# A two-layer Mamba-2 scan on one core: spreading products of 64 columns, exchanged halves for odd tiles, outputs made in pairs

## The chip, the core and the metric

The kernel runs on one core of one Trainium2 chip. The metric is the device time of one execution in microseconds (us), the median of three runs. One core has a tensor engine (PE; its weight loads are listed apart, as PEld), a vector engine (DVE), a scalar engine (ACT), GpSimd (POOL) and a queue that starts transfers (SP). Each engine runs its own list of instructions strictly in the order of the program and waits on semaphores for the others. Matrix products write to eight banks of PSUM, of which two are `ybank`, two `front`, two `dbank`, two `mix`.

## The reference

Eight sequences of 1024 tokens with 256 features go through two Mamba-2 layers and then through three quantised residual blocks. The change lies in the scan of the Mamba-2 layers:

```python
def step(state, inputs):
    dA_t, dt_t, x_t, B_t, C_t = inputs
    state = dA_t[:, :, None, None] * state + (dt_t[:, :, None] * x_t)[..., None] * B_t[:, None, None, :]
    y_t = jnp.einsum('bhpn,bn->bhp', state, C_t)
    return (state, y_t)
...
y = jnp.moveaxis(ys, 0, 1) + Dp[None, None, :, None] * xh
y = y.reshape(b, l, D_INNER)
y = y * _silu(z)
y = y * jax.lax.rsqrt(jnp.mean(y * y, -1, keepdims=True) + EPS) * rms_w
return y @ out_w.T
```

There are 8 heads of 64 channels and a state of 64 values for each channel.

## The kernel before

**Items.** A layer is worked off in 16 items. Item n is a chunk of 128 tokens of four sequences (the blocks b = 0 to 3). Two layers make 32 items. The recurrence over a chunk is written as matrix products. The 512 channels are four channel tiles t = 0 to 3 of 128 channels, and a tile holds two heads, an even one (partitions 0 to 63) and an odd one (64 to 127).

**One item.** `within(n, t, b)` adds what the tokens of the chunk give to each other: two float32 products `dtx` by `m`, one for each head of the tile, which fill the two halves of the partitions of `ybank[t % 2]`. `carried(n, p, t, b)` adds what the state from earlier chunks gives: two products of `state` by `cs` (C, decayed up to each token), over 64 rows each, into the same halves. A float32 product is two records in the trace. `outputs(n, p, t)` calls both for the four blocks of one tile; on its end `y_ready` tells the vector engine, whose `skip` (L1105) reads the bank, adds D times x and frees the bank (`y_skip`). GpSimd then gates the tile (L852), the scalar engine squares it (L712), and `result` (L530) projects the four tiles back to 256 features. `carry(n, b)` spreads the decay exponents of the heads over the partitions (bfloat16 products L470 with the 0/1 matrix `sel`, into `mix`), the scalar engine takes their exponential (`exp_carry`, L708), the vector engine multiplies by C (`scale_c`, L1100), which gives `cs`. `new_state` (L480) makes the chunk's addition to the state, `add_state` (L1115) adds it.

**Two items at once.** All engines have a `step` in which the work for item n stands between the front part of item n + 1: the projections `project_conv(n + 1, 0)` to `(n + 1, 4)` (L381, into `front[0]` and `front[1]` by turns), the convolution with four taps (first tap on GpSimd, L860, and then the three steps of `convolve` on the vector engine, L1072, L1075, L1078, which count `taps`), the decay sums `sum_da` (L399), `split_sums` (L1006 to L1015), `turn_cum` (L407), `project_z` (L381). The order on each engine is written out by hand in its `step`. A bank of `front` is only free for the next projection when the three vector steps on it are done: `project_conv(n + 1, i)` waits for the taps of tile i - 2, `sum_da` for those of the fourth tile, `turn_cum` for those of the fifth.

The vector engine's own order from the point where the outputs begin is: `scale_c` 2 and 3, `convolve` 2 (steps 0 and 1), `skip` 0, `finish_dt` (L998, L1000), `convolve` 2 (step 2), `convolve` 3 (three steps), `skip` 1, `split_sums`, `convolve` 4 (step 0), `skip` 2, `convolve` 4 (steps 1 and 2), `decay_operands`, `first_operands`, `add_state`, `skip` 3.

Of the kernel before, what the change touches and what calls it, by code (L numbers as in the profile page):

```python
# [25 lines left out]
BF16 = mybir.dt.bfloat16  # L26
# [4 lines left out]
P = 128  # L31
# [31 lines left out]
C_END = C_SEL + 2 * P  # L63
# [7 lines left out]
def constants():  # L71
# [6 lines left out]
    for half in range(2):  # L78
        for dup in range(2):
            for part in range(PARTS):  # L80
                for h in range(NH):
                    row = ROWS * half + PARTS * NH * dup + NH * part + h
                    c[row, C_MASK + h * P:C_MASK + (h + 1) * P] = -1 if dup else 1
                    if not dup:
                        odd = h % 2
                        at = C_SEL + P * odd + HD * odd
                        c[row, at:at + HD] = 1
# [46 lines left out]
def ends_sequence(n):  # L134
    return isinstance(n, int) and n % ITEMS >= ITEMS - GROUPS

# [38 lines left out]
def mamba_layers(nc, x, h, out, w):  # L175

    with ExitStack() as ctx:
# [15 lines left out]
        identb, mask, sel = sb("identb", [P, P], BF16), sb("mask", [P, NH, P], BF16), sb("sel", [P, 2, P], BF16)  # L193
# [140 lines left out]
        def _(pe):  # L334
# [118 lines left out]
            def turn_b(n, p):  # L453
                pe.wait_ge(dtx_done, NB * n + 3)
# [4 lines left out]
            def carry(n, b):  # L459

                if b == 0:
                    pe.wait_ge(dtx_done, NB * n + 4)
                elif b == 1:
                    pe.wait_ge(bt_done, n + 1)
                else:
                    pe.wait_ge(cs_done, NB * n + b - 1)
                rows = slice(ROWS * (b % 2), ROWS * (b % 2) + ROWS)
                moving = dmov[rows, b // 2, :, :].rearrange("r (t o) i -> r t o i", o=2)
                for odd in range(2):
                    last = nc.tensor.matmul(mix[b % 2][:, :], sel[rows, odd, :], moving[:, :, odd, :], start=odd == 0, stop=odd == 1)  # L470
                last.then_inc(ec_ready, 1)

            def new_state(n, s):
# [3 lines left out]
                for b in (2 * s, 2 * s + 1):  # L477
                    values = wx[:, b, :, :].rearrange("p (t o) d -> p t o d", o=2)
                    for odd in range(2):
                        last = nc.tensor.matmul(mix[s][HD * odd:HD * odd + HD, (b % 2) * T * HD:(b % 2 + 1) * T * HD],  # L480
                                                bt[:, b, :], values[:, :, odd, :], start=True, stop=True)
# [15 lines left out]
            def outputs(n, p, t):  # L497
                if t == 0:
# [4 lines left out]
                wait(pe, y_skip, T * n + t - 1)  # L503
                if t == 0:
# [4 lines left out]
                else:  # L509
                    for b in range(NB):  # L510
# [1292 lines left out]
```

## Time and profile before

| | |
|---|---|
| median of three runs (lowest to highest) | 1979.9 us (1978.9 to 1980.2) |
| span of the profiled execution | 1980.0 us |
| busy: PE, DVE, ACT, POOL | 92%, 78%, 64%, 60% |
| items | 32, of which 31 are followed by another |
| time from one item's `turn_cum` to the next's | 43.9 us |
| the quantised blocks at the end | about 480 us |

The profiled execution's span and the median are the same within 0.1 us, so times of the trace can be set against the median as they stand. Rows of a timeline give start, length, engine, line, operation, what it writes and reads, the array tile (rows * columns), the shape, and how often it stands in a row; in brackets the idle time before it and who ended it. The ends of products are modelled, so the distance from one start to the next start is the better measure of what a group of products takes.

### The profile page before, as it was taken

To read this page: it belongs to the slowest core of one execution; us is meant where nothing else is said; L and a number is where in the kernel's file an instruction comes from. 1 tells how busy PE (TensorE), PEld (TensorE's weight loads), DVE (VectorE), ACT (ScalarE), POOL (GpSimd) and SP (SyncE) were. 2 spreads that over 40 slices of the span, in tenths; PEclk is the share of its full clock that TensorE was granted. 3 is DMA by queue.
4 is the path that set the end of the run, shared out by engine and by line. 5 is a ranking of instruction groups with operands and counts; after the bars stand their busy time and mean duration, and the time that the engine had idled before them with its cause. 6 is when DMAs were issued, how large, how long until landed. Compare 5 with 4: busy or idle time off the path is not lost. (4 is left out here: it accounts for less than half of the span.)

```text
span 1980.0 us, 36525 instructions
## 1 busy us (share of the span) xinstructions
PE 1819.1 (92%) x12544; PEld 1380.2 (70%) x12544; DVE 1534.9 (78%) x3311; ACT 1260.0 (64%) x2221; POOL 1189.5 (60%) x1032
## 2 busy tenths in 40 slices
PE   5899999999999999999999999999974798988898
PEld 4577776777777777677777776777753677777776
DVE  4777888878778877777777777777635799999986
ACT  3677767776777666777677767777720455555554
POOL 2566666667666655555555555555540687868785
PEclk8899999999999989999999999999985899999999
DMA  4011111111111101111111111110005202012001
GB/s 141 22 39 38 39 48 58 37 42 37 37 37 37 48 28 49 59 39 44 37 37 37 37 48 58 37 42 26 28 11 148 86 1 95 34 41 89 33 12 43
DMA packets 87271, 91.96 MB, mean 46 GB/s; under 512 B 4928, under 2 KB 82448, under 8 KB 87184
## 3 DMA queue, kind: packets, MB, share of 16 engines
q1 hardware_dynamic: 79360, 79.46, 12.4%
q10 hardware_dynamic: 7824, 11.37, 2.3%
q8 instruction: 51, 0.84, 0.2%
q14 instruction: 36, 0.29, 0.0%
HBM read 57.26 MB, written 25.17 MB: 42 GB/s over the span
## 5 line engine op out<-in xcount | busy, mean ns | idle before, releaser
L860 POOL TENSOR_TENSOR L_xc<-L_xpad,L_vec 128x512 f32<-128x512 f32 x160 | 166.2, 1039 | 420.6 <-ACT L_xpad L659 401.3
L381 PE MATMUL L_front<-L_uhi,L_whi 128*128 128x512 f32 x576 | 247.2, 429 | 10.7 <-DVE L_xc L1078 7.3
L530 PE MATMUL L_mix<-L_wo,L_yg 128*128 128x256 f32 x1024 | 238.8, 387 | 3.2 <-POOL L_yg L852 3.2
L381 PE MATMUL L_front<-L_uhi,L_wlo 128*128 128x512 f32 x576 | 229.7, 399 | 0.0
L381 PE MATMUL L_front<-L_ulo,L_whi 128*128 128x512 f32 x576 | 229.7, 399 | 0.0
L1090 DVE TENSOR_TENSOR L_m<-L_dbank,L_gm 128x512 f32<-128x512 f32 x256 | 175.4, 685 | 69.6 <-ACT L_dbank L699 69.1
L530 PEld LDWEIGHTS L_mix<-L_wo,L_yg 128*128 128x128 f32 x1024 | 192.1, 193 | 35.0 <-issue 7.2
L852 POOL TENSOR_TENSOR L_yg<-L_yg,L_sz 128x512 f32<-128x512 f32 x128 | 164.3, 1284 | 85.9 <-DVE L_yg L1105 85.9
L659 ACT ACTIVATE L_xpad<-L_front,L_pbias 128x512 f32<-128x512 f32 x160 | 108.8, 681 | 131.8 <-PE L_front L381 130.9
L697 ACT ACTIVATE L_dbank<-L_dbank 128x512 f32<-128x512 f32 x256 | 148.8, 581 | 46.7 <-PE L_dbank L437 46.6
L1619 POOL TENSOR_TENSOR M_alo<-M_hT,M_ahi 128x512 fp32r<-128x512 f32 x96 | 125.6, 1312 | 75.1 <-DVE M_ahi L1681 75.1
L487 PE MATMUL L_ybank<-L_m,L_dtx 128*64 128x128 f32 x2048 | 161.3, 284 | 5.5 <-DVE L_m L1090 5.4
L493 PE MATMUL L_ybank<-L_cs,L_state 64*64 64x128 f32 x2048 | 161.7, 282 | 0.0
L837 POOL TENSOR_TENSOR L_sq<-L_sq 128x512 f32<-128x512 f32 x96 | 122.0, 1270 | 55.6 <-ACT L_sq L712 52.5
L699 ACT ACTIVATE L_dbank<-L_dbank 128x512 f32<-128x512 f32 x256 | 149.0, 582 | 7.5
L712 ACT ACTIVATE L_sq<-L_yg 128x512 f32<-128x512 f32 x128 | 80.0, 625 | 110.7 <-POOL L_yg L852 110.7
L487 PEld LDWEIGHTS L_ybank<-L_m,L_dtx 128*64 128x64 f32 x2048 | 111.8, 137 | 53.2 <-issue 42.6
L381 PEld LDWEIGHTS L_front<-L_uhi,L_whi 128*128 128x128 f32 x576 | 109.9, 191 | 54.7 <-DVE L_xc L1078 24.5
L1570 ACT ACTIVATE M_g<-M_lin,M_beta,M_gamma 128x512 f32<-128x512 f32 x96 | 73.9, 770 | 110.5 <-PE M_lin L1505 110.5
L869 POOL TENSOR_TENSOR L_wx<-L_dtx,L_decay 128x512 f32<-128x512 f32 x128 | 132.3, 1045 | 7.9 <-DVE L_dtx L1095 7.9
L1626 POOL TENSOR_TENSOR M_alo<-M_g,M_ahi 128x512 fp32r<-128x512 f32 x96 | 134.5, 1421 | 4.2 <-ACT M_ahi L1578 4.1
L493 PEld LDWEIGHTS L_ybank<-L_cs,L_state 64*64 64x64 f32 x2048 | 107.0, 133 | 39.0 <-issue 39.0
(174 smaller groups left out, 4912.5 us busy)
## 6 DMA issues: line engine op xcount, KB each, us to landing
h<-L_hres SPq DMA_DIRECT2D x32, 512.0 KB, 3.0
L_hin<-in_x SPq DMA_DIRECT2D x16, 512.0 KB, 4.6
L_hres<-in_x SPq DMA_DIRECT2D x16, 512.0 KB, 3.8
L_cc<-L_xc ACTq DMA_DIRECT2D x64, 128.0 KB, 2.3
L_hin<-h SPq DMA_DIRECT2D x16, 512.0 KB, 4.7
L_hres<-h SPq DMA_DIRECT2D x16, 512.0 KB, 3.8
M_hin<-h SPq DMA_DIRECT2D x16, 512.0 KB, 6.4
M_xin<-in_x SPq DMA_DIRECT2D x16, 512.0 KB, 6.7
```

The lines of the kernel that those rows point to most:

```text
L381: last = nc.tensor.matmul(to[:, :], ww[:, kd, tile * P:(tile + 1) * P], a[:, kd, :], start=i == 0, stop=i == len(passes) - 1)
L487: nc.tensor.matmul(ybank[t % 2][half, b * P:(b + 1) * P], dtx[:, b, 2 * t + odd, :], m[:, b, 2 * t + odd, :], start=b == 0, stop=False, sk ...
L493: made = nc.tensor.matmul(ybank[t % 2][half, b * P:(b + 1) * P], state[p][half, b, t, :], cs[half, b, t, :], start=False, stop=True, skip_ ...
L530: last = nc.tensor.matmul(mix[1 - s][:, (b % 2) * DM:(b % 2 + 1) * DM], yg[:, t, b * P:(b + 1) * P], wo[layer][:, t, :], start=t == 0, sto ...
L697: nc.scalar.activation(dbank[q % 2][:, :], dbank[q % 2][:, :], ACT.Abs).then_inc(d_abs, 1)
L699: nc.scalar.activation(dbank[q % 2][:, :], dbank[q % 2][:, :], ACT.Exp, scale=-1.0).then_inc(d_exp, 1)
L852: nc.gpsimd.tensor_tensor(yg[:, t, :], yg[:, t, :], sz[:, t, :], ALU.mult).then_inc(y_gated, 1)
L860: nc.gpsimd.tensor_tensor(xc[p][:, q, :].rearrange("p (b i) -> p b i", b=NB), xpad[:, q, :, 0:P], vector(layer, "conv_w", q * TAPS, 1).uns ...
L869: nc.gpsimd.tensor_tensor(wx[:, b, :, :], dtx[:, b, :, :], decay[p][:, b, :].unsqueeze(2).broadcast_to([P, NH, HD]), ALU.mult).then_inc(wx ...
L1090: nc.vector.tensor_tensor(m[:, b, 4 * half:4 * half + 4, :], dbank[half][:, :].rearrange("p (h i) -> p h i", i=P), gm[:, b, :].unsqueeze(1 ...
L1619: nc.gpsimd.tensor_tensor(alo[u][:, kd, :], hT[u][:, kd, :], ahi[u][:, kd, :].bitcast(F32), ALU.subtract).then_inc(h_lo, 1)
L1626: nc.gpsimd.tensor_tensor(alo[u][:, kd, :], g[u][:, kd, :], ahi[u][:, kd, :].bitcast(F32), ALU.subtract).then_inc(g_lo, 1)
```

## The change

`sel` becomes one matrix of 64 columns for all heads, and `carry` makes two products of 64 columns, each into one half of the partitions of `mix` and each of its own, in place of two products of 128 columns that add up. `on_half` gives the heads 0, 3, 4, 7 to the lower half and 1, 2, 5, 6 to the upper: for odd channel tiles the two halves of `cs`, `state`, `sdec` and `sdecay` are exchanged. `carried` reads them accordingly: for odd tiles the output half and the row half differ. `outputs` now makes two tiles (a pair) in one call: first all `within` of both, then `carried` by turns for the two tiles; both counts of `y_ready` come at its end. In the tensor engine's `step`, `outputs(n, p, 0)` makes tiles 0 and 1 in place of tiles 0, 1, 2, and `outputs(n, p, 1)` tiles 2 and 3 in place of tile 3. `turn_b` waits for one more `scale_x` and the first `carry` no longer does. The wait for the cleared halo moves from the clearing to the next reader. The vector engine's order is otherwise what it was.

```diff
-                    if not dup:
-                        odd = h % 2
-                        at = C_SEL + P * odd + HD * odd
-                        c[row, at:at + HD] = 1
+                    c[row, C_SEL:C_SEL + HD] = 1 - dup
...
+def on_half(half):
+    return slice(1, 3) if half else slice(0, 4, 3)
...
             def turn_b(n, p):
-                pe.wait_ge(dtx_done, NB * n + 3)
+                pe.wait_ge(dtx_done, NB * n + 4)
...
             def carry(n, b):
-                if b == 0:
-                    pe.wait_ge(dtx_done, NB * n + 4)
-                elif b == 1:
+                pe.wait_ge(consts_ready, 3)
+                if b == 1:
                     pe.wait_ge(bt_done, n + 1)
...
-                moving = dmov[rows, b // 2, :, :].rearrange("r (t o) i -> r t o i", o=2)
-                for odd in range(2):
-                    last = nc.tensor.matmul(mix[b % 2][:, :], sel[rows, odd, :], moving[:, :, odd, :], start=odd == 0, stop=odd == 1)
+                moving = dmov[rows, b // 2, :, :].rearrange("r (k f) i -> r k f i", f=4)
+                for half in range(2):
+                    last = nc.tensor.matmul(mix[b % 2][HD * half:HD * half + HD, :], sel[rows, :], moving[:, :, on_half(half), :],
+                                            start=True, stop=True)
...
             def carried(n, p, t, b):
...
-                    made = nc.tensor.matmul(ybank[t % 2][half, b * P:(b + 1) * P], state[p][half, b, t, :], cs[half, b, t, :],
+                    rows = slice(HD, 2 * HD) if (odd + t) % 2 else slice(0, HD)
+                    made = nc.tensor.matmul(ybank[t % 2][half, b * P:(b + 1) * P], state[p][rows, b, t, :], cs[rows, b, t, :],
...
-            def outputs(n, p, t):
+            def outputs(n, p, pair):
+                first, second = 2 * pair, 2 * pair + 1
...
-                wait(pe, y_skip, T * n + t - 1)
-                if t == 0:
+                for t in (first, second):
+                    wait(pe, y_skip, T * n + t - 1)
                     for b in range(NB):
-                        pe.wait_ge(cs_done, NB * n + b + 1)
+                        if t == 0:
+                            pe.wait_ge(cs_done, NB * n + b + 1)
                         within(n, t, b)
-                        last = carried(n, p, t, b)
-                else:
-                    for b in range(NB):
-                        within(n, t, b)
-                    for b in range(NB):
-                        last = carried(n, p, t, b)
-                last.then_inc(y_ready, 1)
+                for b in range(NB):
+                    last_first = carried(n, p, first, b)
+                    last_second = carried(n, p, second, b)
+                last_first.then_inc(y_ready, 1)
+                last_second.then_inc(y_ready, 1)
...
                 outputs(n, p, 0)
-                outputs(n, p, 1)
-                outputs(n, p, 2)
...
                 new_state(n, 0)
                 new_state(n, 1)
-                outputs(n, p, 3)
+                outputs(n, p, 1)
```

How the tensor engine's order moves. From the start of the outputs to the next projection (`project_conv(n + 1, 4)`), with the semaphores waited for; here L487 is `within`, L493 `carried`, L381 the projection. Before:

```order
L487 MATMUL L_ybank<-L_m,L_dtx 64x128 [waits L_cs_done]
L487 MATMUL L_ybank<-L_m,L_dtx 64x128
L493 MATMUL L_ybank<-L_cs,L_state 64x128 x2
L487 MATMUL L_ybank<-L_m,L_dtx 64x128 [waits L_y_skip]
L487 MATMUL L_ybank<-L_m,L_dtx 64x128 x7
L493 MATMUL L_ybank<-L_cs,L_state 64x128 x8
L487 MATMUL L_ybank<-L_m,L_dtx 64x128 [waits L_y_skip]
L487 MATMUL L_ybank<-L_m,L_dtx 64x128 x7
L493 MATMUL L_ybank<-L_cs,L_state 64x128 x8
L381 MATMUL L_front<-L_uhi,L_whi 128x512 [waits L_taps]
```

And of the changed kernel, where L489 is `within`, L496 `carried` and L383 the projection:

```order
L489 MATMUL L_ybank<-L_m,L_dtx 64x128 [waits L_cs_done]
L489 MATMUL L_ybank<-L_m,L_dtx 64x128
L489 MATMUL L_ybank<-L_m,L_dtx 64x128 [waits L_y_skip]
L489 MATMUL L_ybank<-L_m,L_dtx 64x128 x7
L496 MATMUL L_ybank<-L_cs,L_state 64x128 x16
L383 MATMUL L_front<-L_uhi,L_whi 128x512 [waits L_taps]
```

The third tile's products have left the place between the first `skip` and the projection, and `carried` stands behind all of `within`. The second place is from the new state (L480, then L482) to `turn_cum` (L407, then L409). Before:

```order
L480 MATMUL L_mix<-L_wx,L_bt 64x256 [waits L_bt_done,L_wx_done,L_cs_done]
L480 MATMUL L_mix<-L_wx,L_bt 64x256 x3
L487 MATMUL L_ybank<-L_m,L_dtx 64x128 [waits L_y_skip]
L487 MATMUL L_ybank<-L_m,L_dtx 64x128 x7
L493 MATMUL L_ybank<-L_cs,L_state 64x128 x8
L407 MATMUL L_front<-L_identb,L_cum 128x128 [waits L_split,L_taps]
```

And of the changed kernel:

```order
L482 MATMUL L_mix<-L_wx,L_bt 64x256 [waits L_bt_done,L_wx_done,L_cs_done]
L482 MATMUL L_mix<-L_wx,L_bt 64x256 x3
L489 MATMUL L_ybank<-L_m,L_dtx 64x128 [waits L_y_skip]
L489 MATMUL L_ybank<-L_m,L_dtx 64x128 x7
L489 MATMUL L_ybank<-L_m,L_dtx 64x128 [waits L_y_skip]
L489 MATMUL L_ybank<-L_m,L_dtx 64x128 x7
L496 MATMUL L_ybank<-L_cs,L_state 64x128 x16
L409 MATMUL L_front<-L_identb,L_cum 128x128 [waits L_split,L_taps]
```

The third tile's products now stand here, between the new state and `turn_cum`. The vector engine's row of instructions at both places is the same in both kernels; of before, from the first `skip` (L1105) to the third:

```order
L1105 SCALAR_TENSOR_TENSOR L_yg<-L_xc,L_vec,L_ybank 128x512 [waits L_y_ready]
L998 SCALAR_TENSOR_TENSOR L_dtv<-L_dtraw,L_dtln 128x32 [waits L_dt_ln]
L1000 TENSOR_TENSOR L_da<-L_dtv,L_aneg 128x32 [waits L_dt_done]
L1078 SCALAR_TENSOR_TENSOR L_xc<-L_xpad,L_vec,L_front 128x512 [waits L_taps]
...
L1072 SCALAR_TENSOR_TENSOR L_front<-L_front,L_vec,L_xc 128x512 [waits L_tap0]
L1105 SCALAR_TENSOR_TENSOR L_yg<-L_xc,L_vec,L_ybank 128x512 [waits L_y_ready]
L1075 SCALAR_TENSOR_TENSOR L_front<-L_xpad,L_vec,L_front 128x512 [waits L_taps]
L1078 SCALAR_TENSOR_TENSOR L_xc<-L_xpad,L_vec,L_front 128x512 [waits L_taps]
```

Nothing moved on this engine. Its instructions count `taps` behind each `skip`.

## Rows read from the trace of the kernel before

**Rows 1.** The page: span, and granted clock of PE in 40 slices, in tenths.

```profile
span 1980.0 us, 36525 instructions
...
PEclk8899999999999989999999999999985899999999
```

**Rows 2.** Stretches: length, busy us of PE, PEld, DVE, ACT, POOL, granted clock, DMA.

```profile
447.84:491.74 43.90, 42.89 (x309) 31.47 (x309) 34.87 (x71) 31.52 (x56) 29.14 (x25) 1.00 0.14 42
942.50:986.40 43.90, 42.88 (x308) 31.48 (x308) 33.76 (x69) 31.49 (x57) 24.15 (x21) 1.00 0.14 42
```

**Rows 3.** Waits of the tensor engine over the whole span: us, times, longest.

```profile
PE L_front L407 <- DVE L_xc L1078: 24.3, 32, 3.8
```

**Rows 4.** The same stretches view, between two `turn_cum`: stretch bound by DVE.

```profile
462.50:477.80 15.30, 15.15 (x77) 10.56 (x75) 14.87 (x36) 9.79 (x18) 5.26 (x5) 1.00 0.32 103
```

**Rows 5.** Timeline of PE, one item, from `carry` to the next `turn_cum`.

```profile
473.88 1.23 PE L470 MATMUL L_mix<-L_dmov,L_sel 64*128 64x512 bf16 x4
...
475.42 0.50 PE L381 MATMUL L_front<-L_uhi,L_whi 128*128 128x512 f32 x1
...
477.01 0.81 PE L470 MATMUL L_mix<-L_dmov,L_sel 64*128 64x512 bf16 x4
478.00 0.44 PE L487 MATMUL L_ybank<-L_m,L_dtx 128*64 128x128 f32 x4 [0.17 <-DVE L_m L1090]
...
480.94 1.09 PE L487 MATMUL L_ybank<-L_m,L_dtx 128*64 128x128 f32 x16
...
482.98 1.09 PE L487 MATMUL L_ybank<-L_m,L_dtx 128*64 128x128 f32 x16
...
485.03 0.50 PE L381 MATMUL L_front<-L_uhi,L_whi 128*128 128x512 f32 x1
...
486.53 0.53 PE L399 MATMUL L_front<-L_da,L_kept 128*128 128x32 f32 x4
...
488.99 1.04 PE L487 MATMUL L_ybank<-L_m,L_dtx 128*64 128x128 f32 x16
...
491.74 0.28 PE L407 MATMUL L_front<-L_identb,L_cum 128*128 128x128 bf16 x2 [0.69 <-DVE L_xc L1078]
```

**Rows 6.** Timeline of DVE in the same item.

```profile
478.26 1.29 DVE L1100 TENSOR_TENSOR L_cs<-L_mix,L_cc 128x512 f32<-128x512 f32 x2 [0.50 <-ACT L_mix L708]
...
481.06 0.75 DVE L1105 SCALAR_TENSOR_TENSOR L_yg<-L_xc,L_vec,L_ybank 128x512 f32<-128x512 f32 x1
...
482.54 0.74 DVE L1078 SCALAR_TENSOR_TENSOR L_xc<-L_xpad,L_vec,L_front 128x512 f32<-128x512 f32 x1
...
484.77 0.75 DVE L1078 SCALAR_TENSOR_TENSOR L_xc<-L_xpad,L_vec,L_front 128x512 f32<-128x512 f32 x1
...
489.42 0.74 DVE L1105 SCALAR_TENSOR_TENSOR L_yg<-L_xc,L_vec,L_ybank 128x512 f32<-128x512 f32 x1
...
490.86 0.75 DVE L1078 SCALAR_TENSOR_TENSOR L_xc<-L_xpad,L_vec,L_front 128x512 f32<-128x512 f32 x1
```

**Rows 7.** Timeline of PE: products over one row half and all columns (scores).

```profile
454.15 1.05 PE L425 MATMUL L_ybank<-L_cc,L_xc 64*128 64x128 f32 x8
```

**Rows 8.** Stretches: the full clock with idle time, near the end.

```profile
1647.90:1651.30 3.40, 1.88 (x17) 1.83 (x17) 2.98 (x7) 1.48 (x3) 2.92 (x4) 1.00 0.01 2
```

**Rows 9.** Stretches: places at which the granted clock fell to 0.50.

```profile
40.20:43.60 3.40, 1.64 (x7) 1.05 (x6) 3.12 (x5) 0.69 (x1) 1.04 (x1) 1.00 0.00 0
43.60:47.00 3.40, 1.72 (x7) 1.36 (x6) 1.65 (x6) 3.05 (x5) 1.04 (x1) 0.50 0.00 0
...
1439.70:1443.10 3.40, 2.36 (x7) 1.54 (x8) 2.17 (x4) 0.67 (x2) 2.32 (x2) 0.50 0.02 5
```

**Rows 10.** Timeline of PE: products at the lower clock; an idle time.

```profile
38.95 0.63 PE L381 MATMUL L_front<-L_uhi,L_whi 128*128 128x512 f32 x1
39.37 0.63 PE L381 MATMUL L_front<-L_ulo,L_whi 128*128 128x512 f32 x1
...
1440.74 1.09 PE L450 MATMUL L_mix<-L_kept,L_xc 128*128 128x128 f32 x4 [2.35 <-DVE L_hres L1131]
```

More of the change, by code:

```diff
@@ L62 @@
 C_SEL = C_MASK + NH * P
-C_END = C_SEL + 2 * P
+C_END = C_SEL + HD
 VECTORS = {"ln_w": KD, "ln_b": KD, "rms_w": T, "conv_w": QCONV * TAPS, "conv_b": QCONV, "dt_bias": NH, "A_log": NH, "D": T}
@@ L192, in mamba_layers @@
         col = kept[:, C_COL:C_COL + 4]
-        identb, mask, sel = sb("identb", [P, P], BF16), sb("mask", [P, NH, P], BF16), sb("sel", [P, 2, P], BF16)
+        identb, mask, sel = sb("identb", [P, P], BF16), sb("mask", [P, NH, P], BF16), sb("sel", [P, HD], BF16)
         ones, power = sb("ones", [P, P]), sb("power", [P, NB])
@@ L477, in new_state @@
                 for b in (2 * s, 2 * s + 1):
[L478 to L481, printed above, removed]
+                    values = wx[:, b, :, :].rearrange("p (k f) d -> p k f d", f=4)
+                    for half in range(2):
+                        last = nc.tensor.matmul(mix[s][HD * half:HD * half + HD, (b % 2) * T * HD:(b % 2 + 1) * T * HD],
+                                                bt[:, b, :], values[:, :, on_half(half), :], start=True, stop=True)
                 last.then_inc(st_ready, 1)
@@ L492, in carried @@
                     half = slice(HD * odd, HD * odd + HD)
-                    made = nc.tensor.matmul(ybank[t % 2][half, b * P:(b + 1) * P], state[p][half, b, t, :], cs[half, b, t, :],
+                    rows = slice(HD, 2 * HD) if (odd + t) % 2 else slice(0, HD)
+                    made = nc.tensor.matmul(ybank[t % 2][half, b * P:(b + 1) * P], state[p][rows, b, t, :], cs[rows, b, t, :],
                                             start=False, stop=True, skip_group_check=True)
                 return made
-            def outputs(n, p, t):
-                if t == 0:
+            def outputs(n, p, pair):
+                first, second = 2 * pair, 2 * pair + 1
+                if pair == 0:
                     pe.wait_ge(m_done, 8 * n + 8)
@@ L684, in exp_sums @@
                 nc.scalar.activation(decay[p][:, :, :], sums[:, 1, :, :], ACT.Exp).then_inc(decay_done, 1)
-                for odd in range(2):
-                    half = slice(HD * odd, HD * odd + HD)
-                    nc.scalar.activation(sdecay[p][half, :, :], sums[half, 2, :, :].rearrange("p b (t o) -> p b t o", o=2)[:, :, :, odd],
+                for half in range(2):
+                    rows = slice(HD * half, HD * half + HD)
+                    nc.scalar.activation(sdecay[p][rows, :, :].rearrange("p b (k s) -> p b k s", s=2),
+                                         sums[rows, 2, :, :].rearrange("p b (k f) -> p b k f", f=4)[:, :, :, on_half(half)],
                                          ACT.Exp).then_inc(decay_done, 1)
@@ L982, in round_constants @@
                 nc.vector.tensor_copy(mask[:, :, :], staged[:, 0:NH * P].rearrange("p (h i) -> p h i", h=NH)).then_inc(consts_ready, 1)
-                nc.vector.tensor_copy(sel[:, :, :], staged[:, NH * P:NH * P + 2 * P].rearrange("p (o m) -> p o m", o=2)).then_inc(consts_ready, 1)
+                nc.vector.tensor_copy(sel[:, :], staged[:, NH * P:NH * P + HD]).then_inc(consts_ready, 1)
             def rest_u(n, kd):
@@ L1052, in set_halo @@
                     dve.wait_ge(cleared, 1)
+                elif isinstance(n, int) and n % ITEMS < GROUPS:
+                    dve.wait_ge(halo_cleared, (n // ITEMS - 1) * GROUPS + g + 1)
                 nc.vector.tensor_copy(xpad[:, :, :, 0:HALO].rearrange("p q b i -> p (q b) i"),
@@ L1059, in clear_halo @@
                 nc.vector.memset(halo[g][:, :, :, :], 0.0).then_inc(halo_cleared, 1)
-                dve.wait_ge(halo_cleared, n // ITEMS * GROUPS + g + 1)
             def convolve(n, layer, p, i, step):
```

3 lines of the change are left out of this document (1 added, 2 removed).

## Prediction

> **What bounds the kernel now.** The page shows the tensor engine (PE) at its full clock through nearly all of the scan, the first 29 of the 40 slices [rows 1]. Then I read the stretches of two single items: one lasts 43.9 us in either layer, and PE is busy for 42.9 of them [rows 2]. So in the scan PE's row of work is the time, less about 1 us an item. The list of PE's waits says what that 1 us is: before `turn_cum` it waits for the vector engine's last tap in all 32 items [rows 3]. This is the warning of this profile: PE is full, but at three places it starts only when the vector engine (DVE) lets it. One is a long stretch: from 462.5 to 477.8 DVE is busy for 14.9 of 15.3 us [rows 4], and `project_conv(n + 1, 3)` starts at 475.42, 1.54 us after the first spreading products at 473.88, though those and the decay product between them need less than that [rows 5]. The others are the first product of the outputs (0.17 us idle) and `turn_cum` (0.69 us idle) [rows 5]. The timelines of PE and DVE side by side [rows 5, 6] then give the time of each part of the change. I use the item that ends at 491.74, since the item of the second layer has the same length and PE time.
>
> **What a group of products costs.** Sixteen records of one kind take 1.02 us from start to next start (480.94 to 482.98 holds two such groups); the first tile, where `within` and `carried` change places every four records, takes 2.94 us for 32 records, 0.37 for four [rows 5]. With a cost e for each change of kind and r for each record, 16r + e = 1.02 and 4r + e = 0.37, so r = 0.054 and e = 0.15 us. At r = 0.054 two array tiles work side by side: the scores' eight records over one row half and all columns last 1.05 us, as long as sixteen of 64 columns [rows 5, 7].
>
> **The change, part by part.**
>
> (1) `carried` of a pair uses all four 64 x 64 tiles of the array by turns. No row shows four at once. The two bounds are 16r + e = 1.02 us for a pair's 32 records (four at once) and 32r + e = 1.88 us (still two at once). I take 1.02, the nearer case: columns shared by two row halves and rows shared by two column halves each run side by side already. The second is L487 [rows 5]; the first is `carry(2)` with `carry(3)`, four records in 0.81 us where the same four with a wait between them need 1.23 [rows 5]. The difference, 0.86 us a pair, stays open for the range.
> The scores' row also bears on what two row halves may do in one bank: `carried` now writes both halves of one bank from different row halves and its sixteen records take no longer than the sixteen of `within`, which have no row halves. The Trainium skill ("TensorEngine Tiling (Array Packing)", Restrictions and Gotchas) says that different row tiles cannot access the same PSUM bank at the same time. By that rule a pair's 32 records would run one after the other, at the scores' 0.12 us each 3.9 us, an estimate that would add 31 x 2 x 2.9 = 180 us to the sum; the trace does not agree with the rule.
>
> (2) `outputs(n, p, 0)`. Its first blocks start at 478.00 as before, since that waits for DVE's `weigh`. `within` for blocks 2 and 3 waits for `scale_c` 2 and 3, which end at 479.55 [rows 6]. The two spreading products for block 2 now take the two column halves at once, so the exponential starts about one product (0.2 us) earlier, and so does `scale_c`: 479.35. PE goes on at 479.43 with 4 + 16 records of `within` (20r + e = 1.23) and `carried` (1.02), and is done at 481.68. On PE that is a gain: tiles 0 and 1 were done at 482.98.
>
> (3) But `skip` 0 could start at 481.06 before, 0.12 us after its tile's last product; now at 481.8, 0.7 us later. Behind it in DVE's order stand `finish_dt` and the last tap of tile 2, which ends at 483.28 [rows 6], now 483.98. `project_conv(n + 1, 4)` needs that tap (PE follows a tap after 0.05 us): 484.03. Before, the 2.05 us of tile 2's outputs covered this; now PE stands idle from 481.68 to 484.03, 2.35 us. The projection takes 1.50 (485.03 to 486.53). `sum_da` needs DVE's next three taps, which ended at 485.52, now 486.22: PE starts it at 486.28, 0.25 us **earlier** than before, after another 0.75 us idle.
>
> (4) `outputs(n, p, 1)` starts 0.25 earlier than 488.99, so at 488.74, and makes two tiles: 32r + e = 1.88 and 1.02, done at 491.65. `skip` 2 waits for that: 491.77 instead of 489.42, 2.35 us later. Behind it stand the last two taps of tile 4 (2.19 us from the start of `skip` 2 to the end of the last tap), and for them waits `turn_cum`: 494.09 instead of 491.74. PE is idle for 2.45 us before it.
>
> (5) Work further on keeps its distance to `turn_cum`: the four projections, scores, `result`, and then DVE's full stretch of rows 4 follow from it. `gate` 2 comes sooner relative to it. The spreading products of blocks 0 and 1 get shorter by two products, 0.45 us, but `project_conv(n + 1, 3)` waits for DVE in any case: worth nothing. `turn_b` starts some 0.1 us later, hidden by the same wait. `new_state` and the exponentials have the same number of instructions. The halo waits act at the change of layers: nothing.
>
> The sum without the clock: **+2.35 us an item**, times 31 items that have a next one, +73 us: 1980 + 73 = 2053 us. The last item has no taps behind its skips; I count it as unchanged.
>
> (6) **The clock.** PE would now stand idle for 2.35 and 2.45 us in each item, and for 0.75 between. What rows show: a stretch with 1.52 us of idle time kept the full clock, 2.4 GHz [rows 8]; after a stretch with 1.76 us idle it fell to 1.2 GHz (at 43.6), and in an idle time of 2.35 us it fell again (at 1439.7) [rows 9, 10]. The new idle times are on the side on which it fell. The lower clock lasted 3.4 us or more each time; a product of 512 columns then takes 0.42 us instead of 0.23 [rows 10, 5], so 3.4 us lose about 1.55. I estimate one and a half falls an item (both idle times can cause one, neither does always, and part of the lower clock falls on waiting): 1.5 x 1.55 = 2.3 us, times 31 = +72 us. Bounds: none, 0; two in each item with double length, 31 x 2 x 2.3 = +143.
>
> Forecast: 2053 + 72 = **2125 us**.
>
> **Rivals.**
> A, the clock holds in the scan: 2053 us. For it: idle times of 0.7 us never mattered there. Against: rows 9.
> B, `carried` stays at two tiles at once. Then `skip` 0 and with it `turn_cum` come 0.86 us later, and the second pair adds 0.86: 31 x 1.72 = +53, so 2178 us with the clock falling, 2106 with it held. For it: no row shows four at once.
> C, faster: the bound is PE's own work, and DVE makes good its lateness. PE's outputs take 4.98 (tiles 0, 1) + 2 x 2.04 = 9.06 us before and would take 3.68 + 2.90 = 6.58; with 0.45 in `carry` that is 2.93 less: 31 x 2.93 = -91, 1889 us. It decides from the point where the new idle times of PE (2.35 + 0.75 + 2.45 us, less the 0.7 of before) stay under 2.9 us together, that is where a pair's last product and the tap that PE needs next are under 1.2 us apart; the rows have 2.2 to 2.4, of which 0.75 is `skip` itself. I see no room for it.
> D, the gains and the waits cancel, through taps that overtake: 1980.
>
> **How the numbers follow.** Clock falls, four tiles: 0.58 (2085 to 2165). A: 0.17. B: 0.16 (most of it between 2106 and 2190). C and cases between it and no change: 0.05. D: 0.02. Remainder: slower, but by under 60 us, 0.02. The range from 2045 to 2185 takes in A, the forecast with its own bounds for the clock but the worst, and most of B. A measurement of this kernel tells 0.2% (4 us) from no change. Faster 0.05, same 0.02, slower 0.93.
>
> **What would show it.** In the changed profile: PE idle 2.3 us before the fifth `project_conv` (released by L1081), 0.7 before `sum_da`, 2.4 before `turn_cum`; DVE idle before `skip` 0 (0.7) and `skip` 2 (some 2.5), released by L496; 32 records of `carried` in about 1.0 us (1.9 under B); `turn_cum` to `turn_cum` 46.3 us where the clock is full and about 48.6 on average; the row of the granted clock with 7 to 9 in the scan. It is wrong if PE's idle time before `turn_cum` stays under 1 us, which would mean that the third `skip` does not hold the taps back.

## The result and the profile after

| | before | after |
|---|---|---|
| median (lowest to highest), us | 1980.05 (1978.9 to 1981.7) | 2098.79 (2097.2 to 2101.1) |
| ratio to before | 1 | 1.0599 [1.0584, 1.0614] |
| span of the profiled execution | 1980.0 | 2096.1 |
| one item with the full clock, us | 43.9 | 45.9 (from experiment 3) |
| mean of 28 items (without the first, the last and the one at the change of layer) | 43.9 | 47.8 |

The change makes the kernel 6.0% slower. The 31 times from one `turn_cum` to the next add up to 1375.6 us before and 1498.0 after, which is 122.4 us more. The rest of the span (above all the last item and the quantised blocks) is 6.3 us shorter. So all of the loss is in the items. No item of after ran at the full clock from end to end; the 45.9 us are measured in experiment 3, which has the order of after and the full clock.

The page of after: span, busy time of PE, and the granted clock in tenths. Held against [rows 1], the row of the clock hardly differs in the scan.

```profile
span 2096.1 us, 36619 instructions
...
PE 1798.3 (86%) x12544; PEld 1380.0 (66%) x12544; DVE 1513.5 (72%) x3311; ACT 1256.4 (60%) x2221; POOL 1190.1 (57%) x1032
...
PEclk8899999999999998999999999999997699999999
```

But tenths are coarse, and a 9 is anything from 0.90. The stretches view over the same 1290 us of the scan gives the mean granted clock, the last value but two: first the kernel before, then after.

```profile
60.00:1350.00 1290.00, 1255.43 (x8958) 920.23 (x8958) 1004.45 (x2046) 921.22 (x1634) 772.79 (x652) 0.99 0.14 41
```

```profile
60.00:1350.00 1290.00, 1141.24 (x8280) 848.02 (x8280) 909.54 (x1896) 845.13 (x1506) 717.90 (x605) 0.94 0.13 38
```

Three items of after in a row, in the same view. None has the full clock, against 1.00 in [rows 2].

```profile
386.57:433.23 46.66, 41.47 (x309) 31.07 (x309) 33.81 (x71) 31.40 (x57) 29.21 (x25) 0.96 0.14 39
433.23:481.24 48.01, 42.83 (x308) 32.20 (x309) 33.84 (x71) 31.39 (x57) 29.22 (x25) 0.93 0.12 38
481.24:529.93 48.69, 43.20 (x309) 31.62 (x309) 33.80 (x71) 31.40 (x57) 29.20 (x25) 0.93 0.12 38
```

The waits of PE in after, over the whole span. The first line answers to [rows 3], where it was 24.3 us. The second (before `project_conv`) has no counterpart of any size in before.

```profile
PE L_front L409 <- DVE L_xc L1081: 76.5, 32, 3.8
PE L_front L383 <- DVE L_xc L1081: 64.1, 33, 4.5
```

The timeline of PE in the item that begins at 386.57, to be held against [rows 5]. Both pairs, both idle times, and the lower clock are in it.

```profile
418.20 1.31 PE L489 MATMUL L_ybank<-L_m,L_dtx 128*64 128x128 f32 x20 [0.16 <-DVE L_cs L1103]
419.44 1.10 PE L496 MATMUL L_ybank<-L_cs,L_state 64*64 64x128 f32 x32
422.38 0.57 PE L383 MATMUL L_front<-L_uhi,L_whi 128*128 128x512 f32 x1 [1.84 <-DVE L_xc L1081]
422.75 0.63 PE L383 MATMUL L_front<-L_ulo,L_whi 128*128 128x512 f32 x1
423.18 0.63 PE L383 MATMUL L_front<-L_uhi,L_wlo 128*128 128x512 f32 x1
...
427.91 1.92 PE L489 MATMUL L_ybank<-L_m,L_dtx 128*64 128x128 f32 x32
429.76 1.10 PE L496 MATMUL L_ybank<-L_cs,L_state 64*64 64x128 f32 x32
433.23 0.39 PE L409 MATMUL L_front<-L_identb,L_cum 128*128 128x128 bf16 x2 [2.37 <-DVE L_xc L1081]
```

The 32 records of `carried` take 1.10 us where sixteen took 1.09. Then PE stands idle for 1.84 us. The products behind it start 0.43 us apart instead of 0.23, which is the lower of the two levels of the clock, 1.2 GHz. The stretch from 422.67 confirms it (granted clock 0.50, with PE busy throughout):

```profile
422.67:426.08 3.41, 3.41 (x12) 2.77 (x11) 2.49 (x4) 3.41 (x7) 2.84 (x3) 0.50 0.36 77
```

The vector engine in the same item, against [rows 6]. It now waits for a pair's last product at both skips, and the last taps (L1081) stand behind.

```profile
420.58 0.75 DVE L1108 SCALAR_TENSOR_TENSOR L_yg<-L_xc,L_vec,L_ybank 128x512 f32<-128x512 f32 x1 [0.98 <-PE L_ybank L496]
421.24 0.18 DVE L1000 SCALAR_TENSOR_TENSOR L_dtv<-L_dtraw,L_dtln 128x32 f32<-128x32 f32 x1
...
421.58 0.75 DVE L1081 SCALAR_TENSOR_TENSOR L_xc<-L_xpad,L_vec,L_front 128x512 f32<-128x512 f32 x1
...
430.90 0.75 DVE L1108 SCALAR_TENSOR_TENSOR L_yg<-L_xc,L_vec,L_ybank 128x512 f32<-128x512 f32 x1 [2.53 <-PE L_ybank L496]
...
432.35 0.75 DVE L1081 SCALAR_TENSOR_TENSOR L_xc<-L_xpad,L_vec,L_front 128x512 f32<-128x512 f32 x1
```

### The profile page after: what moved, and what is told of

It is laid out like the page before. It is cut to its first block and busy times, and to the rows that moved or that the text cites. A ratio compares the mean times of both kernels' runs of the same rounds, so it can differ in the third digit from the quotient of the medians.

```text
span 2096.1 us, 36619 instructions
## 1 busy us (share of the span) xinstructions
PE 1798.3 (86%) x12544; PEld 1380.0 (66%) x12544; DVE 1513.5 (72%) x3311; ACT 1256.4 (60%) x2221; POOL 1190.1 (57%) x1032
## 5 line engine op out<-in xcount | busy, mean ns | idle before, releaser
L383 PE MATMUL L_front<-L_uhi,L_whi 128*128 128x512 f32 x576 | 264.1, 459 | 66.5 <-DVE L_xc L1081 64.1
L383 PE MATMUL L_front<-L_uhi,L_wlo 128*128 128x512 f32 x576 | 246.6, 428 | 0.0
L383 PE MATMUL L_front<-L_ulo,L_whi 128*128 128x512 f32 x576 | 245.7, 427 | 0.0
L1108 DVE SCALAR_TENSOR_TENSOR L_yg<-L_xc,L_vec,L_ybank 128x512 f32<-128x512 f32 x128 | 94.7, 740 | 133.3 <-PE L_ybank L496 133.3
L383 PEld LDWEIGHTS L_front<-L_uhi,L_whi 128*128 128x128 f32 x576 | 118.8, 206 | 108.3 <-DVE L_xc L1081 79.7
L489 PE MATMUL L_ybank<-L_m,L_dtx 128*64 128x128 f32 x2048 | 142.4, 283 | 19.8 <-DVE L_cs L1103 9.8
L489 PEld LDWEIGHTS L_ybank<-L_m,L_dtx 128*64 128x64 f32 x2048 | 117.8, 141 | 51.0 <-DVE L_cs L1103 26.2
L695 ACT ACTIVATE L_sz<-L_front,L_pbias 128x512 f32<-128x512 f32 x128 | 88.2, 689 | 91.3 <-PE L_front L383 88.6
L383 PEld LDWEIGHTS L_front<-L_uhi,L_wlo 128*128 128x128 f32 x576 | 119.5, 208 | 29.2
```

The costliest lines, as they stand in the source:

```text
L383: last = nc.tensor.matmul(to[:, :], ww[:, kd, tile * P:(tile + 1) * P], a[:, kd, :], start=i == 0, stop=i == len(passes) - 1)
L489: nc.tensor.matmul(ybank[t % 2][half, b * P:(b + 1) * P], dtx[:, b, 2 * t + odd, :], m[:, b, 2 * t + odd, :], start=b == 0, stop=False, sk ...
```

## The experiments

Each kernel was run beside the kernel before; the ratios are to that, with their 95% intervals. "Item" is the time from one `turn_cum` to the next.

**1. All of the change but the pairs.** The column matrix, the exchanged halves and the moved waits of the change, with the outputs made tile by tile as before:

```diff
-            def outputs(n, p, pair):
-                first, second = 2 * pair, 2 * pair + 1
+            def outputs(n, p, t):
...
-                for b in range(NB):
-                    last_first = carried(n, p, first, b)
-                    last_second = carried(n, p, second, b)
```

> The changed kernel with its spreading products of 64 columns and its exchanged halves, but with the outputs made tile by tile in the places of the kernel before. Theory (the loss comes from where the pair's outputs stand and from the clock that falls in the waits): 1980 us within 3, since the two spreading products saved lie in front of a projection that waits for the vector engine anyway, and the clock stays full. Rival (the spreading products, or reading the exchanged halves, cost something themselves): above 1985 us. Rival (the tensor engine's work alone sets the end): about 1966 us (0.45 us an item less).

Measured: 1977.75, ratio 0.9994 [0.9984, 1.0004]; item 43.86. These parts cost and save nothing, as expected. The whole loss comes with the outputs in pairs, at the places where the pairs stand.

**2. The pairs without the exchanged halves.** The kernel before with the new `outputs` alone, so a pair's `carried` can use only two array tiles at once:

```diff
+                for b in range(NB):
+                    last_first = carried(n, p, first, b)
+                    last_second = carried(n, p, second, b)
...
-                outputs(n, p, 1)
-                outputs(n, p, 2)
```

> The kernel before with one part of the change: the outputs in pairs at the new places, with the old spreading products and without exchanged halves, so that only two array tiles can work at once in the carried products. Theory: a pair's 32 carried records take 1.9 us instead of 1.1, and both waits on the vector engine move by that: a clean item of 45.9 + 2 x 0.85 + 0.2 = 47.8 us, in all about 2155 us (2130 to 2180) with the clock falling as often as in the changed kernel. Rival (four tiles at once save nothing): the changed kernel's 2099 us.

Measured: 2103.87, ratio 1.0628 [1.0600, 1.0656]. The forecast of 2155 was a miss. Timeline of PE in its item that begins at 388.02, then two of its items as stretches:

```profile
422.58 1.96 PE L493 MATMUL L_ybank<-L_cs,L_state 64*64 64x128 f32 x32
426.17 0.50 PE L381 MATMUL L_front<-L_uhi,L_whi 128*128 128x512 f32 x1 [1.62 <-DVE L_xc L1076]
...
436.94 0.28 PE L407 MATMUL L_front<-L_identb,L_cum 128*128 128x128 bf16 x2 [2.16 <-DVE L_xc L1076]
```

```profile
340.63:388.02 47.39, 42.18 (x308) 31.53 (x309) 33.96 (x71) 31.52 (x57) 29.22 (x25) 1.00 0.13 39
388.02:436.94 48.92, 43.72 (x308) 32.74 (x309) 33.82 (x71) 31.51 (x57) 29.22 (x25) 0.97 0.12 38
```

The 32 records take 1.96 us, against 1.10 in after. So four array tiles do run at once in after, and both ends of step (1) are seen: about 1.9 and about 1.0. Both pairs together cost this kernel 1.46 us an item (47.39 against the 45.93 of experiment 3). The miss is in the clock: with idle times of 1.62 and 2.16 us it fell only in every third or fourth item. In the 28 items counted above there are 8 falls, all of them at the wait of 2.16 us and none at that of 1.62; in after there are 38. So the full use of the array, which saves 31 x 1.46 = 45 us, gave only 5 us in the end, because after loses more to the clock.

**3. The same waits, filled.** After, with products into a free bank that nobody reads, where PE would stand idle:

```diff
                 outputs(n, p, 0)
                 if more:
+                    fill(8)
                     project_conv(n + 1, 4)
...
                 outputs(n, p, 1)
                 if more:
+                    fill(10)
```

> The changed kernel with 8 and 10 products of 512 columns more in each item, which nobody reads, in the tensor engine's two long waits (before the fifth projection and before turn_cum); they go to a bank that is free there. No order on any other engine changes. Theory (a part of the loss is the clock, which falls because of the waits and costs some 60 us): the granted clock stays full in the scan, every item takes the 45.9 us of the changed kernel's items without a fall, 2040 us (2030 to 2055), though the tensor engine has 4 us more work in an item. Rival (the falls cost nothing of their own, or come from something else): 2095 us or more. Bound from the other side: if the fillers delay what follows, some 0.2 us an item, 6 us.

Measured: 2040.49, ratio 1.0300 [1.0283, 1.0317]. One item of it:

```profile
375.87:421.80 45.93, 43.94 (x325) 31.40 (x327) 33.90 (x71) 31.37 (x57) 29.17 (x25) 1.00 0.13 40
```

No order is changed here, the vector engine still waits at both skips (0.98 and 2.08 us), and 58.3 us are gone: that is what the clock costs in after. The items last 45.9 us at the full clock. The other 60 us of after's 119 are what the waits add beyond the work that PE saves.

**4. The third skip behind the last taps.** After, with one line moved on the vector engine:

```diff
-                skip(n, layer, p, 2)
                 if more:
                     convolve(n + 1, layer1, 1 - p, 4, 1)
                     convolve(n + 1, layer1, 1 - p, 4, 2)
+                skip(n, layer, p, 2)
```

> The changed kernel with one instruction moved on the vector engine: the third skip stands behind the last two taps of the fifth convolution. Theory: the tensor engine no longer waits before turn_cum (2.4 us idle now), a clean item is 43.4 us, and one place of idle time is left in which the clock may fall: 1985 us (1965 to 2005). Rival (the loss is in the products, or further on): above 2080 us.

Measured: 2060.53, ratio 1.0423 [1.0401, 1.0445]: about a third of the gain that was named (38 us of 114). The wait before `turn_cum` is gone, but an item without a fall lasts 44.8 us and not 43.4. The scalar engine, and PE beside it, show why:

```profile
423.55 0.63 ACT L714 ACTIVATE L_sq<-L_yg 128x512 f32<-128x512 f32 x1 [5.98 <-POOL L_yg L854]
424.09 0.71 ACT L673 ACTIVATE L_xc<-L_xc,L_cbias 128x512 f32<-128x512 f32 x1
424.71 0.67 ACT L695 ACTIVATE L_sz<-L_front,L_pbias 128x512 f32<-128x512 f32 x1
```

```profile
425.42 0.50 PE L383 MATMUL L_front<-L_uhi,L_whi 128*128 128x512 f32 x1 [0.93 <-ACT L_sz L695]
```

The later skip makes gate 2 on GpSimd later. Square 2 waits 5.98 us for it on the scalar engine. Behind it stands the first `silu_z`, the activation of the gates, which reads the bank that the third `project_z` needs; so that waits too. A wait had moved to another engine. In two items of three the clock also still fell, behind the idle time of 1.83 us before `project_conv(n + 1, 4)`.

**5. Experiment 4 with square 2 behind the second `silu_z`.**

```diff
                 square(n, 1)
-                square(n, 2)
                 if more:
                     silu_conv(n + 1, layer1, 1 - p, 3)
                     silu_z(n + 1, layer1, 0)
                     keep_halo(n + 1, 1 - p)
                     silu_z(n + 1, layer1, 1)
+                square(n, 2)
```

> The run with the third skip late (2060.5 us), with the scalar engine's square of the third tile moved behind the second gate activation (silu_z 1). New theory for that run's miss: the loss moved to the scalar engine, where the square of tile 2 waits for the gated tile and holds silu_z 0 and with it project_z 2 back by 1.3 us. Then the square sums come at 12.3 us after turn_cum again (13.6 in that run) and a clean item takes 43.5 us (44.8 there): 2020 us (2000 to 2040), the rest being falls of the clock after the one wait left. Rival (the decay operands behind the late skip are what is late): no change, 2060.

Measured: 2034.50, ratio 1.0271 [1.0254, 1.0288]. In the second layer an item without a fall lasts 43.55 us, as the theory says. In the first it stays at 44.8. So there is one more holder in the first layer.

**6. Both skips late.** Experiment 4, and skip 0 behind the last tap of tile 2:

```diff
-                skip(n, layer, p, 0)
                 if more:
-                    finish_dt(n + 1, layer1, 1 - p)
                     convolve(n + 1, layer1, 1 - p, 2, 2)
+                skip(n, layer, p, 0)
+                if more:
+                    finish_dt(n + 1, layer1, 1 - p)
```

> As the run before, and the first skip moved behind the last tap of the third convolution as well. Theory: the projection no longer waits for the pair's outputs, but the sum of the decays still waits for three taps (about 1.7 us idle): a clean item of 42.7 us, 1945 us (1930 to 1975, more if the clock falls there), faster than both kernels. Rival (the tensor engine's waits only change places, because the vector engine is the bound): no better than the run before.

Measured: 2001.73, ratio 1.0113 [1.0091, 1.0135]. The forecast of 1945 was a miss, and so was its item of 42.7 us: it lasts 44.2. The wait before `project_conv` is gone, and 1.84 us now stand before `sum_da`, since skip 0, `finish_dt` and the taps of tile 3 follow on DVE. That much was expected (1.7). What the forecast left out is the wait of PE for the first `silu_z`, known from experiment 4; it is still there, in all 31 items:

```profile
402.98 0.63 PE L401 MATMUL L_front<-L_da,L_kept 128*128 128x32 f32 x4 [1.84 <-DVE L_xc L1081]
```

```profile
PE L_front L383 <- ACT L_sz L695: 23.0, 31, 0.9
```

**7. Experiment 6 with square 2 late**, by the same edit as in experiment 5:

> The run with both skips late (2001.7 us) with the same move on the scalar engine. Theory: a clean item of 42.9 us in place of 44.2: 1960 us (1950 to 1975), so faster than both kernels. Rival (decay operands): 2000.

Measured: 2003.55, ratio 1.0115 [1.0098, 1.0131]. No gain, where 1960 was named: a miss. But the late square did what it was moved for. The wait of 23.0 us above is gone, and two other things have taken its place. In the first layer PE now waits before `turn_u` (L343, the turning of the inputs of item n + 2) for the last `silu_z`, 15 times:

```profile
PE L_front L343 <- ACT L_sz L695: 14.3, 15, 1.1
```

In the second layer no such wait follows, but the clock falls. In its 14 inner items there are 14 falls, where experiment 6 has 4. One of these items, then one of experiment 6 with the full clock:

```profile
1045.10:1089.62 44.52, 41.71 (x312) 30.44 (x308) 34.15 (x69) 31.16 (x56) 24.14 (x21) 0.96 0.14 41
```

```profile
1133.07:1177.20 44.13, 40.34 (x308) 29.71 (x309) 34.04 (x70) 31.15 (x56) 24.17 (x21) 1.00 0.13 42
```

PE is busy for 1.37 us longer, which is the lower clock. Without it the item would last some 43.2 us, an estimate from these two rows; that is what experiment 8 measures for the second layer.

**8. The products put where PE waits.** Experiment 7, with `within` of tile 2 between `project_conv` and `sum_da`, and with one wait for all four `cs` ahead of the last `within` of tile 1, in place of a wait ahead of each `within` of tile 0 (`within` doesn't read `cs`):

```diff
                 outputs(n, p, 0)
                 if more:
                     project_conv(n + 1, 4)
+                tile_within(n, 2)
+                if more:
                     sum_da(n + 1)
...
+                    if decayed and b == NB - 1:
+                        pe.wait_ge(cs_done, NB * n + NB)
```

> As the run before, and on the tensor engine: the products within the chunk no longer wait for the decayed C (the wait stands ahead of the carried ones), and those of the third tile stand between the fifth projection and the sum of the decays, where it waited. Theory: another 1.1 us an item, 41.8 us: 1920 us (1905 to 1945). Rival (the vector engine's taps then set the end of the stretch): within 10 us of the run before.

Measured: 1973.95, ratio 0.9963 [0.9949, 0.9978]. This is faster than both kernels, if only by 0.4% against before; the 1920 was a miss. Items last 44.2 us in the first layer and 43.2 in the second, with the full clock. GpSimd and the vector engine in the item that begins at 363.54, and the waits of PE, give two causes:

```profile
404.23 1.04 POOL L868 TENSOR_TENSOR L_xc<-L_xpad,L_vec 128x512 f32<-128x512 f32 x1 [0.75 <-ACT L_xpad L665]
...
408.37 1.29 POOL L860 TENSOR_TENSOR L_yg<-L_yg,L_sz 128x512 f32<-128x512 f32 x1 [0.91 <-DVE L_yg L1114]
409.63 2.34 POOL L851 TENSOR_TENSOR L_hres<-L_hres,L_mean 128x1024 f32<-128x1024 f32 x1
412.05 1.90 POOL L854 TENSOR_TENSOR L_hres<-L_hres,L_rstd 128x1024 f32<-128x1024 f32 x1
413.90 1.26 POOL L860 TENSOR_TENSOR L_yg<-L_yg,L_sz 128x512 f32<-128x512 f32 x1
```

```profile
405.30 0.76 DVE L1081 SCALAR_TENSOR_TENSOR L_front<-L_front,L_vec,L_xc 128x512 f32<-128x512 f32 x1 [1.30 <-POOL L_xc L868]
```

```profile
PE L_front L409 <- DVE L_xc L1087: 47.3, 31, 3.8
...
PE L_front L343 <- ACT L_sz L700: 13.6, 15, 1.1
```

One: between gates 2 and 3 (L860) GpSimd normalises the residual for 4.3 us, in the first layer only. The last `silu_z` waits for gate 3, and PE for that, 15 times. Two: the fifth tile's first tap (L868) comes late, DVE waits 1.30 us for it and PE 1.5 us before `turn_cum`.

**9, 10, 11. The first cause (9), both (10), the second alone (11).** The residual's normalisation in two parts, around the gates:

```diff
+                if next_layer == 0:
+                    norm_residual(n + 1, c + p, 1 - p)
                 gate(n, 2)
-                if next_layer == 0:
-                    norm_residual(n + 1, c + p, 1 - p)
                 gate(n, 3)
                 add_squares(n, 1)
                 add_squares(n, 2)
+                if next_layer == 0:
+                    scale_residual(n + 1, 1 - p)
```

And the fifth tile's first tap earlier, on GpSimd and, with `raw_conv`, which writes the `xpad` that the tap reads, on the scalar engine:

```diff
+                    silu_conv(n + 1, layer1, 1 - p, 1)
+                    raw_conv(n + 1, layer1, 1 - p, 4)
                 if more2:
                     norm(n + 2, p)
...
+                    first_tap(n + 1, layer1, 1 - p, 4)
+                gate(n, 0)
                 gate(n, 1)
```

> The paired kernel with its vector order and its tensor order changed (e6_paired_reordered), and on GpSimd the residual's normalisation (L851, 2.3 us, and L854, 1.9 us, in the items of the first layer only) taken apart: the subtraction ahead of gate 2, where GpSimd waits anyway, the multiplication behind the second sum of squares. Theory (the first layer's items last 44.2 us and the second's 43.2 because these two stand between gate 2 and gate 3, so that the fourth silu of z and with it turn_u come late): items of the first layer 43.3, PE's wait before turn_u (0.9 us) gone, 15 x 0.9 = 14 us less, 1960. Rival (the first layer's 1 us comes from somewhere else): 1974 as before.

> e9_split_residual, and the fifth tile's first tap earlier: on the scalar engine raw_conv(n + 1, 4) ahead of the four norms, on GpSimd first_tap(n + 1, 4) ahead of gate 0. In e6_paired_reordered DVE waits 1.30 us for this tap and PE 1.48 us before turn_cum. Theory (turn_cum is held by that chain alone): up to 1.3 us an item in both layers, 31 x 1.3 = 40 us less than e9_split_residual, 1920 if e9_split_residual gives 1960; items 42.0. Rival (something else ends the wait soon after, e.g. the scores' chain or gate 0, which is now 1 us later and with it the squares): within 10 us of e9_split_residual.

> e6_paired_reordered with the fifth tile's first tap earlier alone, without the split of the residual's normalisation. Theory: 1974 - 40 = 1934 if the two changes don't touch each other; if gate 3 behind the residual still sets the first layer's length, only the second layer gains: 1974 - 20 = 1954.

Measured: 1957.68 for the first alone (0.9880 [0.9863, 0.9896]), 1935.49 for the second alone (0.9766 [0.9750, 0.9782]), and **1917.41 for both (0.9676 [0.9660, 0.9692])**. All three are within 3 us of what the theory gives (for the second alone 1934, if the two don't touch each other). One item of each kernel, in the order of experiments 8, 9 and 10:

```profile
363.54:407.77 44.23, 40.02 (x309) 29.86 (x309) 34.00 (x72) 31.11 (x57) 29.28 (x24) 1.00 0.14 41
```

```profile
356.00:399.23 43.23, 39.90 (x309) 29.77 (x309) 33.65 (x72) 31.16 (x57) 29.23 (x25) 1.00 0.15 42
```

```profile
387.78:429.61 41.83, 39.86 (x309) 29.75 (x309) 34.23 (x72) 31.28 (x57) 29.15 (x25) 1.00 0.15 44
```

In the last of them nothing stands before `turn_cum` (timeline of PE):

```profile
428.41 1.10 PE L496 MATMUL L_ybank<-L_cs,L_state 64*64 64x128 f32 x32
429.61 0.28 PE L409 MATMUL L_front<-L_identb,L_cum 128*128 128x128 bf16 x2
```

PE is busy for 39.86 us an item, 3.03 less than in before [rows 2], and 2.07 of these have become time. What did not is idle time of PE, 1.97 us an item where before has 1.01; the largest parts are 0.71 us before `project_conv(n + 1, 4)` and 0.55 before `sum_da`.

**12. The earlier tap on the kernel before.** The edit of the fifth tile's first tap and nothing of the change:

> The kernel before with the same move of the fifth tile's first tap and nothing else. There turn_cum waits 0.7 us an item. Theory: that wait comes from the vector engine's own order (the taps of the fifth tile stand behind skip 2), not from GpSimd's tap, so nothing or a little: 1970 to 1980. If it is the tap, 31 x 0.7 = 22 us less: 1958.

Measured: 1989.27, ratio 1.0042 [1.0026, 1.0059]. Slower by 8 us and 9 us above what was expected; items of the first layer last 44.5 us. The 40 us that this edit gives in experiment 10 (1957.7 to 1917.4) are not there without the pairs and their order: in before, the taps stand behind skip 2. The loss is in the first layer alone, where PE now waits for `silu_z` (4.4 us in 13 items, no such wait in before). That this comes from the later gate 0 was not tested.

## Why the prediction was right

Sign and reason held, and the time came out 26 us below the 2125 that was named. By its steps; times are from the item's `turn_cum`.

**(1)** The nearer end, four tiles at once, was the true one (1.10 us for 32 records, with 1.96 where the halves are not exchanged). The prediction also gave 3.9 us for these records by the rule of the Trainium skill ("TensorEngine Tiling (Array Packing)", Restrictions and Gotchas) that different row tiles cannot access one bank at the same time. That working takes every record by itself. But a pair writes to two banks, and by the rule products of one row half into the two banks could still run side by side, so an estimate by it is 1.9 us. The 1.10 us of after don't agree with that either. Nor does `carried` in before, sixteen records from both row halves into one bank, which one by one at the scores' 0.12 us would take 1.9:

```profile
402.10 1.09 PE L493 MATMUL L_ybank<-L_cs,L_state 64*64 64x128 f32 x16
```

**(2)** Pair 0 was to be done at 33.84 and skip 0 to start at 33.96. Skip 0 started at 34.01 (420.58 less 386.57). Held.

**(3)** `project_conv` was to start at 36.19, after 2.35 us of idle time. It started at 35.81, after 1.84. The term that failed is the stretch from skip 0 to the end of the last tap of tile 2, taken over from before as 2.22 us: it took 1.75 (420.58 to 422.33). One small instruction made it so. In before, the first of `finish_dt` took 0.67 us, while GpSimd worked on a large product; in after 0.18. DVE and then GpSimd in before:

```profile
481.72 0.67 DVE L998 SCALAR_TENSOR_TENSOR L_dtv<-L_dtraw,L_dtln 128x32 f32<-128x32 f32 x1
```

```profile
481.31 1.04 POOL L860 TENSOR_TENSOR L_xc<-L_xpad,L_vec 128x512 f32<-128x512 f32 x1 [1.77 <-ACT L_xpad L659]
```

It ended at 482.39, GpSimd's at 482.35. In after GpSimd's ended at 420.94, before `finish_dt` began:

```profile
419.90 1.04 POOL L862 TENSOR_TENSOR L_xc<-L_xpad,L_vec 128x512 f32<-128x512 f32 x1 [1.50 <-ACT L_xpad L660]
```

The traces have the same in every item. In before and in experiments 1 and 12 this instruction began during a GpSimd product of 128 x 512 in 31 of 32 cases; it then took 0.39 to 0.82 us and ended 0.044 to 0.049 us behind that product. In after it took 0.18 or 0.19 us in the 31 cases without one. So its duration varies and its end is tied to that of the other; no run moved the one to see the other follow.

**(4)** With the clock full (experiment 3), skip 2 came at 43.60 where 43.93 was said, and the next `turn_cum` at 45.93 where 46.25 was said. In after the idle time before it was 2.37 us, 2.45 predicted. The mechanism was right; most of the 0.38 us that `project_conv` started earlier in step (3) runs through.

**(5)** Held in the sum: the outputs began 30.17 us after `turn_cum` in after, 30.16 in before, and experiment 1 shows that the shorter spreads bring nothing by themselves. Small waits of PE did grow in place of the work saved: 0.3 us in each item before the spreading products of block 1 (9.6 us in all), and 9.8 us in all for `cs`. The last item, counted as unchanged, and the blocks behind it were 6.3 us shorter.

**The sum without the clock** was +73 us. It was 31 x 2.02 = +62.

**(6) The clock** was put at +72 us. It was 122.4 - 62 = 60 by the items, and 58.3 by experiment 3. In the 28 items counted above there were 1.36 falls an item and not 1.5, at 1.4 us each and not 1.55. But nine of the 38 falls lasted 6.8 us and not 3.4, so the time at the lower clock was 5.7 us an item, above the 5.1 of the prediction, and each us of it cost less, 0.33 us where 0.46 was taken. The prediction's upper bound for the clock (+143) was also worked out too low: two falls of double length at 1.55 for each 3.4 us are 6.2 us an item, 192 in all. The reading behind the term, that an idle time of 1.8 us or more lets the clock fall, was too simple: experiment 2 has idle times of 1.62 and 2.16 us in each item, and the clock falls in one of three or four. Idle times of 1.82 to 1.92 us came with 6 falls in 28 items in experiment 6, 16 in experiment 7 and 18 in experiment 4. What decides was not settled. So that the size of this term came out near is in part luck: the number of falls was a guess, and in experiment 2, where the same reading was used, the forecast was off by 51 us.

Together: 22.6 us less in the items (some 10 from the waits, 12 from the clock) and 6.3 less behind them, less the 2.7 by which the median lies above the profiled span, is the 26.

**The rivals.** A (clock holds, 2053): experiment 3 made it, and it gives 2040. B (two tiles at once): experiment 2, 2104. That is near the 2106 that was named for a held clock, but by chance, since the clock fell there now and then. C (1889) named the true size of the gain on PE, 2.93 us an item against 3.03 measured. It had no room in after, as the prediction said, but it has in a kernel whose other engines are put in order: experiment 10 has 2.07 of it.

## The runs together

| kernel | us | item without a fall |
|---|---|---|
| before | 1980 | 43.9 |
| after | 2098.8 | none (45.9 by experiment 3) |
| 1, tile by tile | 1977.8 | 43.9 |
| 2, pairs, same halves | 2103.9 | 47.4 |
| 3, waits filled | 2040.5 | 45.9 |
| 4, skip 2 late | 2060.5 | 44.8 |
| 5, and square 2 late | 2034.5 | 44.8, 43.6 |
| 6, both skips late | 2001.7 | 44.2 |
| 7, and square 2 late | 2003.6 | 44.2, none (44.6 with a fall) |
| 8, and `within` of tile 2 in the wait | 1974.0 | 44.2, 43.2 |
| 9, and residual split | 1957.7 | 43.2 |
| 10, and first tap early | **1917.4** | 41.8 |
| 11, 10 without the residual split | 1935.5 | 43.0, 41.8 |
| 12, before, first tap early | 1989.3 | 44.5, 43.9 |

Two values are those of the first and the second layer.

## What to carry to other kernels

Before work is batched on the engine that sets the time, look at what the batch's last result releases, and at what stands behind that reader in its engine's order: here 3 us of saved work an item on PE brought two idle times of 1.8 and 2.4 us, since taps stood behind the skips that wait for a pair. Here the saving became time only when each holder in the chain was moved out of the way, on one engine after the other. The first moves gave less than named (experiments 4, 6, 7 and 8), since the next holder was not yet known, and all of them together made 1917 us out of 2099. Price a new idle time of the tensor engine twice, once for itself and once for the clock, and measure the second by filling the wait with idle products.

## What the runs showed of the hardware

Products of 64 rows by 64 columns on all four quarters of the array, with both row halves writing into one bank, run four at once: 32 records in 1.10 us in after, against 1.96 in experiment 2, where two run at once. No row of before could show this.

The granted clock doesn't follow the length of an idle time alone. In experiment 2 it held through 28 idle times of 1.62 us and most of those of 2.16 us. Behind 1.82 to 1.92 us it fell 6, 16 and 18 times in 28 items in experiments 6, 7 and 4. In experiment 3, where after's waits were filled with unread products, it stayed full.

A vector instruction of 128 x 32 values that began during a GpSimd product of 128 x 512 took 0.39 to 0.82 us and ended 0.04 to 0.05 us after it (31 cases each in before and in experiments 1 and 12); without one it took 0.18 or 0.19 (31 cases in after).
